# Transposing the rows of a softmax group on TensorE: plain fp32 transposes against rounded-fp32 products with an identity

## The chip, the cores and the metric

One core of one Trainium2 chip runs the whole program. The metric is the device time of one execution in microseconds. The kernel before took 1397.86 us (median of 3 runs, 1396.4 to 1399.81).

## The reference, cut to what matters

Eight batch elements of 512 x 512 floats pass through four residual layers. Only the third one, an attention with one extra key per query, touches the change.

```python
x = x + T[step] @ x                                  # layer 0
x = x + x @ W1[subject].T + b1[subject]              # layer 1
# layer 2, 16 heads of 32; seq1 = x, seq2 = the side input
q = ((seq2 + b_self) @ Wq + bq)                      # 512 queries
k = ((concat(seq1 + b_prev, seq2 + b_self)) @ Wk + bk)
v = (concat(seq1, seq2) @ Wv + bv)
score_prev = where(key < length, q . k[:512] * SCALE, -inf)
score_self = (q * k[512:]).sum(-1) * SCALE           # one self key per query
w = softmax(concat(score_prev, score_self))
x = x + (w[..., :-1] @ v[:512] + w[..., -1:] * v[512:]) @ Wo + bo
x = x + x @ W3[cat] + b3[cat]                        # layer 3
```

## The kernel before, in words

**Tiling.** P = 128 partitions, D = 512. A 512 x 512 matrix is C = 4 blocks of 128 rows. The program runs a body once per batch element: body(0), a loop over 1 to 6, body(7). Dense products use split fp32: each operand is held as a rounded high part and a rounded low part (type F32R, "rounded fp32"), and `product` (L404 to L408) issues three rounded matmuls, high x high (L406), high x low (L407), low x high (L408). Each of them is one matmul of 128 x 512 with a stationary operand of 128 columns.

**The attention.** Its 16 heads go in G = 4 groups of HG = 4 heads, so there are 32 groups in the program. In a group TensorE first makes the scores with queries on the partitions, two heads at a time (8 tiles, `max_tile`, L562), and VectorE takes the row maxima (L1086) and the negated maximum of the row including the self score (L1091), which it writes into `rows`. Then VectorE forms the argument of the self weight (L1099), ScalarE its exponential (L759), and VectorE splits that into a high part (L1105) and a low part (L1107). After this `rows` holds, per block of 128 queries, 13 columns: a one, four negated maxima, four high and four low parts of the self weights.

**The rows.** These 13 columns are needed as 13 rows, because the second pass computes the scores the other way round (keys on partitions, queries along the free dimension, `prob_tile`, L578) and takes the negated maximum as extra rows of the contraction. `transpose_rows` (L591 to L598) turns them: four `pe.transpose` (L597), one per block of 128 queries, with the 13 columns as stationary operand and the 128 x 128 identity as moving operand, into the PSUM bank `pv`. VectorE copies the 13 x 512 result to `qst` (L1114), then its first 5 rows to two more heads (L1117, twice), and ScalarE to the fourth head (L772). The first tile of `prob_tile` waits for L1114 and the first L1117, the second tile for the other L1117 and for L772. ScalarE takes exponentials of the tiles (L780), and `weigh` (L617) multiplies them with the values.

**What sets the order.** Every engine's order is written out by hand; engines meet through counting semaphores. On TensorE `body` (from L663) puts chunks of dense products between the attention's instructions (`beside_next`; a chunk is the three matmuls of `product`). Behind the eight max tiles stand `tail` = 4 or 5 chunks (none in the last body's last group), then `transpose_rows`, then `behind` = 2 chunks (0 in that last group), then `prob_tile` 0 and 1. On VectorE the order around the copy differs by group: in group 0 `split_k` (L1076, which waits for ScalarE's L742) stands between L1107 and L1114; in group 3 `sum_x1` (L1039) does, except in the last body; in groups 1 and 2 nothing does. In group 3 the chunks behind the transposes are of the next element's layer 0, and their first matmul waits for `sum_x1` of a bank (L424 to L425).

**Types.** `rows` is declared as plain fp32, and L1091 and L1105 write it through a rounded view; L1107 and the memset of the ones write it plain. The identity stands in `cst` as plain fp32, beside `blocks` and `ones`. A second constant, `selw`, is loaded into a free part of `probs` and rounded once by ScalarE into `selw_r` (L914), which signals `selw_ready`. `bias_columns` (L509 to L515) uses the corner `ident[0:2, 0:2]` for eight tiny transposes in the first body.

Of the kernel before, what the change touches and what calls it, by code (L numbers as in the profile page):

```python
# [25 lines left out]
F32 = mybir.dt.float32  # L26
F32R = mybir.dt.float32r
I32 = mybir.dt.int32
ALU = mybir.AluOpType
ACT = mybir.ActivationFunctionType  # L30
AX = mybir.AxisListType

P = 128
B = 8
D = 512
C = D // P
DH = 32
G = 4
HG = P // DH
# [6 lines left out]
ROWS = 1 + 3 * HG  # L46
# [15 lines left out]
def build(nc, x_blk, xT, Tt, w1_blk, b1, seqT, wq, wk, wv, wo, bq, bk, bv, bo, b_prev, b_self,  # L62
          w3_blk, b3, steps, subjects, lengths, cats, consts, sels, selw, iota, out):
    with ExitStack() as ctx:
        def sb(name, shape, dt=F32):
            return ctx.enter_context(nc.sbuf_tensor(name, shape, dt))

        def sem(name):
            return ctx.enter_context(nc.semaphore(name))
# [15 lines left out]
        v_sb = sb("v_sb", [P, C, D])  # L85
        probs = sb("probs", [P, C, HG, D])
# [3 lines left out]
        q_lo = sb("q_lo", [P, D], F32R)  # L90
        k_lo = sb("k_lo", [P, D], F32R)
        vself = sb("vself", [P, 2, D])
        cst = sb("cst", [P, P + HG + DH])
        ident, blocks, ones = cst[:, 0:P], cst[:, P:P + HG], cst[:, P + HG:]
        selw_r = sb("selw_r", [P, P], F32R)
        mx = sb("mx", [P, C, HG])
        arg = sb("arg", [P, C, HG])
        rows = sb("rows", [P, C, ROWS])
        negm = rows[:, :, 1:1 + HG]
        bcol = sb("bcol", [P, 7, C])  # L100
        BQ, BKSELF, BK, BV, BO, B1, B3 = range(7)
# [12 lines left out]
        pv = ctx.enter_context(nc.psum_tensor("pv", [P, D], F32))  # L114
        ms = ctx.enter_context(nc.psum_tensor("ms", [P, D], F32))
        nself = pv[:, 0:C * HG].rearrange("p (c h) -> p c h", h=HG)
        eself = pv[:, C * HG:2 * C * HG].rearrange("p (c h) -> p c h", h=HG)
# [30 lines left out]
        arg_ready, eself_ready = sem("arg_ready"), sem("eself_ready")  # L148
        ehi_ready, elo_ready, ones_set = sem("ehi_ready"), sem("elo_ready"), sem("ones_set")
        rowsT_ready, rows_in, last_row_in = sem("rowsT_ready"), sem("rows_in"), sem("last_row_in")  # L150
        selw_ready, wb_ready, u_ready = sem("selw_ready"), sem("wb_ready"), sem("u_ready")
# [7 lines left out]
        def wait(eng, s, value):  # L159

            if not (isinstance(value, int) and value <= 0):
                eng.wait_ge(s, value)
# [62 lines left out]
        def cols(m):  # L225
            return slice(P * m, P * m + P)
# [5 lines left out]
        def _(sp):  # L232
# [139 lines left out]
                stage(m, flat(x_blk[0:1, m]), None, 0)  # L372
                start_xt(m)
            for dst, src in ((len_i[:, :], lengths), (vself[0:B, 0, :], iota), (cst[:, :], consts),
                             (probs[0:HG, 1].rearrange("p h n -> p (h n)"), sels), (probs[:, 2, 0, 0:P], selw),
                             (bvec[:, 0, :], b_self), (bvec[:, 1, :], b_prev),
                             (bcol[:, BQ], bq), (bcol[:, BKSELF], bk), (bcol[:, BK], bk),
                             (bcol[:, BV], bv), (bcol[:, BO], bo)):
                sp.dma_start(dst, src).then_inc(consts_in, 16)
# [23 lines left out]
        def _(pe):  # L403
# [105 lines left out]
            def bias_columns(n):  # L509

                pe.wait_ge(bias_kept, n + 1)
                wait(pe, bias_ready, n)
                for c in range(C):
                    mm = pe.transpose(ms[:, 2 * c:2 * c + 2], v_sb[0:2, n, cols(c)], ident[0:2, 0:2])
                mm.then_inc(bias_mm, 1)  # L515

            def out_order(step):
# [10 lines left out]
            def body(i, last):  # L528
# [7 lines left out]
                if at_start(i):  # L536
                    bias_columns(0)
                    bias_rows(1)
                for kc in range(C):
                    key(i, 0, kc)  # L540
                if at_start(i):
                    bias_columns(1)
# [48 lines left out]
                def transpose_rows(g):  # L591

                    group = G * i + g
                    pe.wait_ge(ones_set, 1)
                    pe.wait_ge(elo_ready, group + 1)
                    for c in range(C):
                        mm = pe.transpose(pv[0:ROWS, cols(c)], rows[:, c, :], ident)  # L597
                    mm.then_inc(rowsT_ready, 1)  # L598

                def spread_self(g):  # L600
# [62 lines left out]
                for g in range(G):  # L663
                    between, tail, behind, first, close = shares[g]
                    max_tile(g, 0)
                    for t in range(1, TILES):
                        beside_next(between[t - 1])
                        if t == 1:
                            self_scores(g)
                            if g:  # L670
                                begin_sums(g - 1)
                        if t == TILES - 1 and g:
                            sums(g - 1)
                        max_tile(g, t)
                    beside_next(tail)
                    transpose_rows(g)
                    beside_next(behind)
                    prob_tile(g, 0)
                    prob_tile(g, 1)
                    beside_next(first)  # L680
                    prob_tile(g, 2)
                    prob_tile(g, 3)
                    weigh(g, 0)
                    prob_tile(g, 4)
                    prob_tile(g, 5)
                    weigh(g, 1)
                    prob_tile(g, 6)
                    spread_self(g)
                    prob_tile(g, 7)
                    weigh(g, 2)  # L690
                    beside_next(close)
                    weigh(g, 3)
# [21 lines left out]
        def _(act):  # L714
# [79 lines left out]
            def x1_hi_block(m):  # L794
                act.wait_ge(x1_sum, m + 1)
                act.activation(x1h[:, m], v_sb[:, m], ACT.Copy).then_inc(x1_hi, 1)
# [114 lines left out]
                        hi(x2_s[:, 0, kc], raw_t(0, kc), t_hi)  # L911
            act.wait_ge(consts_in, 12 * 16)
            act.activation(bvs[:, 0], bvec[:, :, :].rearrange("p v c -> p c v"), ACT.Copy).then_inc(bvs_hi, 1)
            act.activation(selw_r[:, :], probs[:, 2, 0, 0:P], ACT.Copy).then_inc(selw_ready, 1)  # L914
            x1_hi_block(2)
            body(0, False)
            with act.Fori(1, B - 1) as i:
# [82 lines left out]
        def _(dve):  # L1000
# [79 lines left out]
            def max_tile(i, g, t):  # L1080

                group, c, h0 = G * i + g, t // 2, 2 * (t % 2)
                n = TILES * group + t + 1
                dve.wait_ge(m_ready, n)
                wait(dve, negm_ready, n - TILES)
                dve.tensor_reduce(mx[:, c, h0:h0 + 2], sc[t % 2][:, :, :], AX.X, ALU.max).then_inc(red_ready, 1)  # L1086
                if t == 0:
                    dve.wait_ge(ss_ready, group + 1)
                    wait(dve, rowsT_ready, group)
                dve.wait_ge(red_ready, n)  # L1090
                dve.scalar_tensor_tensor(out=negm[:, c, h0:h0 + 2].bitcast(F32R), in0=mx[:, c, h0:h0 + 2], scalar=-1.0,  # L1091
                                         in1=nself[:, c, h0:h0 + 2], op0=ALU.mult, op1=ALU.min).then_inc(negm_ready, 1)

            def self_argument(i, g):

                group = G * i + g
                dve.wait_ge(negm_ready, TILES * (group + 1))
                wait(dve, eself_ready, group)
                dve.tensor_tensor(arg[:, :, :], negm, nself, ALU.subtract).then_inc(arg_ready, 1)  # L1099

            def split_self(i, g):

                group = G * i + g
                dve.wait_ge(eself_ready, group + 1)
                dve.tensor_copy(rows[:, :, 1 + HG:1 + 2 * HG].bitcast(F32R), eself).then_inc(ehi_ready, 1)  # L1105
                dve.wait_ge(ehi_ready, group + 1)
                dve.tensor_tensor(rows[:, :, 1 + 2 * HG:], eself, rows[:, :, 1 + HG:1 + 2 * HG], ALU.subtract  # L1107
                                  ).then_inc(elo_ready, 1)

            def spread_rows(i, g):  # L1110
# [35 lines left out]
            def body(i, last):  # L1146
# [23 lines left out]
                for g in range(G):  # L1170
                    for t in range(TILES):
                        max_tile(i, g, t)
                        if g == G - 1 and not last and t == 3:
                            sum_x1(i + 1, 0)
                    self_argument(i, g)
                    split_self(i, g)
                    if g == G - 1 and not last:
                        sum_x1(i + 1, 1)
# [49 lines left out]
            def small_constants():  # L1228
# [6 lines left out]
                dve.wait_ge(bvs_hi, 1)  # L1235
                dve.tensor_tensor(bvs[:, 1], bvec[:, :, :].rearrange("p v c -> p c v"), bvs[:, 0].bitcast(F32),
                                  ALU.subtract).then_inc(bvs_lo, 1)
            dve.memset(rows[:, :, 0:1], 1.0).then_inc(ones_set, 1)
            for kc in range(C):
                lo(x2_s[:, 1, kc], x2_s[:, 0, kc], kc, t_hi, kc + 1, t_lo)  # L1240
            for m in range(C):
# [62 lines left out]
```

## Time and profile before

| | |
|---|---|
| median of the runs, us | 1397.86 |
| time of the profiled execution, us | 1400.51 |
| its span, us | 1398.7 |
| TensorE busy | 1357.2 us, 97% |
| VectorE, ScalarE, GpSimd busy | 57%, 42%, 41% |
| mean granted TensorE clock | 0.994 of full |

All times are of one execution, measured by the hardware profiler. "PE" is TensorE's matmuls, "PEld" its weight loads, "DVE" VectorE, "ACT" ScalarE, "POOL" GpSimd. A matmul's duration runs from its start to the modelled end of its results, and consecutive matmuls overlap; how many of them TensorE gets through is read from the distance between starts.

### The profile page before, as it was taken

To read this page: it belongs to the slowest core of one execution; us is meant where nothing else is said; L and a number is where in the kernel's file an instruction comes from. 1 tells how busy PE (TensorE), PEld (TensorE's weight loads), DVE (VectorE), ACT (ScalarE), POOL (GpSimd) and SP (SyncE) were. 2 spreads that over 40 slices of the span, in tenths; PEclk is the share of its full clock that TensorE was granted. 3 is DMA by queue.
4 is the path that set the end of the run, shared out by engine and by line. 5 is a ranking of instruction groups with operands and counts; after the bars stand their busy time and mean duration, and the time that the engine had idled before them with its cause. 6 is when DMAs were issued, how large, how long until landed. Compare 5 with 4: busy or idle time off the path is not lost.

```text
span 1398.7 us, 18807 instructions
## 1 busy us (share of the span) xinstructions
PE 1357.2 (97%) x6368; PEld 902.3 (65%) x6368; DVE 791.0 (57%) x1243; ACT 583.6 (42%) x855; POOL 566.6 (41%) x240
## 2 busy tenths in 40 slices
PE   7999999999999999999999999999999999999988
PEld 5666568655785557755587565866658666686645
DVE  4366644666455665456654566546764567536653
ACT  4344542454325534254343544434443344523442
POOL 4145450445404644046440563316623255324432
PEclk9999999999999999999999999999999999999989
DMA  6555533653347522565236562363634537243440
GB/s 208 117 137 71 140 121 47 99 80 125 106 55 107 92 101 98 72 96 107 81 106 80 79 150 68 93 90 52 150 105 73 80 45 165 90 77 48 65 116 30
DMA packets 68889, 133.66 MB, mean 96 GB/s; under 512 B 10783, under 2 KB 11039, under 8 KB 66480
## 3 DMA queue, kind: packets, MB, share of 16 engines
q1 hardware_dynamic: 68856, 133.24, 46.1%
q8 instruction: 19, 0.31, 0.1%
q14 instruction: 14, 0.11, 0.0%
HBM read 72.34 MB, written 10.54 MB: 59 GB/s over the span
## 4 chain that ended last, share of the span: by engine, by line
PE 77%; DVE 8%; ACT 8%; issue 4%; POOL 2%; DMA 0%; ACTq 0%; SPq 0%; DVEq 0%
PE gb L406 16%; PE gb L407 15%; PE gb L408 15%; PE sc L562 8%; PE pv L617 7%; PE sc L578 6%; DVE mx L1086 6%; ACT probs L780 6%; PE ms L635 3%; PE pv L588 2%; PE sc L406 1%; ACT at_s L792 1%; PE sc L407 1%; PE sc L408 1%; POOL probs L942 1%
## 5 line engine op out<-in xcount | busy, mean ns | idle before, releaser
L942 POOL TENSOR_TENSOR probs<-probs 128x2048 f32<-128x2048 f32 x80 | 367.3, 4600 | 378.3 <-PE pv L617 376.4
L1086 DVE TENSOR_REDUCE mx<-sc 128x2 f32<-128x1024 f32 x256 | 313.4, 1224 | 133.2 <-PE sc L562 130.2
L780 ACT ACTIVATE probs<-sc 128x1024 f32<-128x1024 f32 x256 | 246.6, 1024 | 41.4 <-PE sc L578 41.4
L578 PE MATMUL sc<-qst,kst 101*128 101x512 f32 x512 | 174.7, 436 | 13.2 <-ACT probs L780 7.0
L562 PE MATMUL sc<-kst,qst 97*128 97x512 f32 x512 | 171.4, 416 | 1.2 <-DVE mx L1086 1.1
L578 PEld LDWEIGHTS sc<-qst,kst 101*128 101x128 f32 x512 | 83.2, 191 | 121.7 <-ACT probs L780 102.7
L939 POOL TENSOR_TENSOR q_lo<-q_f,q_hi 128x512 fp32r<-128x512 f32 x24 | 30.8, 1283 | 302.5 <-ACT q_f L734 302.2
L617 PE MATMUL pv<-probs,v_sb 128*32 128x512 f32 x1024 | 137.6, 609 | 2.7 <-ACT probs L780 2.7
L562 PEld LDWEIGHTS sc<-kst,qst 97*128 97x128 f32 x512 | 88.2, 188 | 69.2 <-issue 29.0
L926 POOL TENSOR_TENSOR qst<-raw,kst 128x512 fp32r<-128x512 f32 x32 | 41.7, 1323 | 119.1 <-ACT kst L724 119.1
L749 ACT ACTIVATE vself<-gb 128x512 f32<-128x512 f32 x32 | 19.1, 598 | 164.1 <-PE gb L408 164.1
L1124 DVE TENSOR_TENSOR vself<-ms,vself 128x512 f32<-128x512 f32 x32 | 22.1, 691 | 109.9 <-PE ms L606 109.9
L1058 DVE SCALAR_TENSOR_TENSOR xres<-gb,bcol,xres 128x512 f32<-128x512 f32 x48 | 35.4, 750 | 53.9 <-PE gb L408 53.9
L732 ACT ACTIVATE q_hi<-gb,bcol 128x512 fp32r<-128x512 f32 x32 | 22.0, 688 | 99.5 <-PE gb L408 95.3
L406 PE MATMUL gb<-x_s,wblk 128*128 128x512 f32 x128 | 53.1, 415 | 8.0 <-DVE x_s L1003 7.9
L818 ACT ACTIVATE x_s<-sc 128x512 fp32r<-128x512 f32 x32 | 19.1, 598 | 95.3 <-DVE sc L1050 95.3
L765 ACT ACTIVATE ms<-ms 128x512 f32<-128x512 f32 x32 | 18.6, 582 | 92.9 <-PE ms L635 92.9
L617 PEld LDWEIGHTS pv<-probs,v_sb 128*32 128x32 f32 x1024 | 20.2, 108 | 54.4 <-issue 41.8
L1131 DVE TENSOR_TENSOR vself<-pv,vself 128x512 f32<-128x512 f32 x32 | 22.0, 689 | 57.1 <-PE pv L617 57.1
L1138 DVE TENSOR_TENSOR ms<-ms,vself 128x512 f32<-128x512 f32 x32 | 22.2, 694 | 55.9 <-ACT ms L767 55.7
L406 PE MATMUL gb<-ts_s,wq_s 128*128 128x512 f32 x128 | 50.9, 398 | 2.7 <-POOL ts_s L952 2.7
L406 PE MATMUL gb<-ts_s,wk_s 128*128 128x512 f32 x128 | 52.6, 411 | 0.0
(156 smaller groups left out, 2863.9 us busy)
## 6 DMA issues: line engine op xcount, KB each, us to landing
qst<-q_hi SPq DMA_DIRECT2D x64, 256.0 KB
kst<-k_hi SPq DMA_DIRECT2D x64, 256.0 KB
ts_s<-wo_parts SPq DMA_DIRECT2D x16, 1024.0 KB, 5.8
raw<-in_w_blk SPq DMA_DIRECT2D x36, 256.0 KB, 2.6
raw<-in_Tt SPq DMA_DIRECT2D x32, 256.0 KB, 5.4
qst<-q_lo SPq DMA_DIRECT2D x32, 256.0 KB
kst<-k_lo SPq DMA_DIRECT2D x32, 256.0 KB
out_t<-xres SPq DMA_DIRECT2D x32, 256.0 KB, 2.0
```

The costliest lines, as they stand in the source:

```text
L406: pe.matmul(dst, lhs(0), rhs(0), start=start, stop=False)
L407: pe.matmul(dst, lhs(0), rhs(1), start=False, stop=False)
L408: return pe.matmul(dst, lhs(1), rhs(0), start=False, stop=stop)
L562: mm = pe.matmul(sc[t % 2][:, j], qst[0:K_MAX, slot, h0 + j, cols(c)], kst[0:K_MAX, slot, h0 + j, :], start=True, stop=True)
L578: mm = pe.matmul(sc[t % 2][:, j], kst[0:K_ALL, slot, h0 + j, cols(c)], qst[0:K_ALL, slot, h0 + j, :], start=True, stop=True)
L617: mm = pe.matmul(pv[row:row + DH, :], v_sb[:, c, P * g + row:P * g + row + DH], probs[:, c, h], start=(c == 0), stop=(c == C - 1), tile_po ...
L635: mm = pe.matmul(ms[row:row + DH, :], ones, probs[:, c, h], start=False, stop=last_part, tile_position=(0, row))
L780: act.activation(probs[:, t // 2, 2 * (t % 2):2 * (t % 2) + 2], sc[t % 2][:, :, :], ACT.Exp).then_inc(probs_ready, 1)
L926: pool.tensor_tensor(dst, raw[:, slot], hi_part.bitcast(F32), ALU.subtract).then_inc(ready, 1)
L942: pool.tensor_tensor(probs[:, c], probs[:, c], probs[:, other], ALU.add).then_inc(ready, 1)
L1058: dve.scalar_tensor_tensor(out=xres[:, m], in0=gb[m % 2][:, :] if bank is None else bank, scalar=bcol[:, bias, m:m + 1], in1=xres[:, m], o ...
L1086: dve.tensor_reduce(mx[:, c, h0:h0 + 2], sc[t % 2][:, :, :], AX.X, ALU.max).then_inc(red_ready, 1)
```

## The change

The four plain transposes of `transpose_rows` become four matmuls with the same operands and shapes, both operands now of the rounded type. The data arrives rounded: `rows` is declared F32R, so L1107's low part and the ones are written accordingly. The identity moves from `cst` to the constant that ScalarE rounds once: `selw` is 256 columns wide and holds the selector and the identity, and `sel_r` takes both. TensorE therefore waits for `selw_ready` in two more places. The transposes of `bias_columns` stay transposes and read the identity through a plain view.

```diff
-        cst = sb("cst", [P, P + HG + DH])
-        ident, blocks, ones = cst[:, 0:P], cst[:, P:P + HG], cst[:, P + HG:]
-        selw_r = sb("selw_r", [P, P], F32R)
+        cst = sb("cst", [P, HG + DH])
+        blocks, ones = cst[:, 0:HG], cst[:, HG:]
+        sel_r = sb("sel_r", [P, 2 * P], F32R)
+        selw_r, ident = sel_r[:, 0:P], sel_r[:, P:]
-        rows = sb("rows", [P, C, ROWS])
+        rows = sb("rows", [P, C, ROWS], F32R)
...
             def bias_columns(n):
                 pe.wait_ge(bias_kept, n + 1)
+                pe.wait_ge(selw_ready, 1)
...
-                    mm = pe.transpose(ms[:, 2 * c:2 * c + 2], v_sb[0:2, n, cols(c)], ident[0:2, 0:2])
+                    mm = pe.transpose(ms[:, 2 * c:2 * c + 2], v_sb[0:2, n, cols(c)], ident[0:2, 0:2].bitcast(F32))
...
                     pe.wait_ge(ones_set, 1)
+                    pe.wait_ge(selw_ready, 1)
                     pe.wait_ge(elo_ready, group + 1)
                     for c in range(C):
-                        mm = pe.transpose(pv[0:ROWS, cols(c)], rows[:, c, :], ident)
+                        mm = pe.matmul(pv[0:ROWS, cols(c)], rows[:, c, :], ident, start=True, stop=True)
...
-            act.activation(selw_r[:, :], probs[:, 2, 0, 0:P], ACT.Copy).then_inc(selw_ready, 1)
+            act.activation(sel_r[:, :], probs[:, 2, 0, 0:2 * P], ACT.Copy).then_inc(selw_ready, 1)
...
-                dve.tensor_tensor(rows[:, :, 1 + 2 * HG:], eself, rows[:, :, 1 + HG:1 + 2 * HG], ALU.subtract
+                dve.tensor_tensor(rows[:, :, 1 + 2 * HG:], eself, rows[:, :, 1 + HG:1 + 2 * HG].bitcast(F32), ALU.subtract
```

## Rows read from the trace of the kernel before

**Rows 1.** The page: TensorE's busy time; granted clock in 40 slices of the span.

```profile
PE 1357.2 (97%) x6368; PEld 902.3 (65%) x6368; DVE 791.0 (57%) x1243; ACT 583.6 (42%) x855; POOL 566.6 (41%) x240
...
PEclk9999999999999999999999999999999999999989
```

**Rows 2.** The page: the chain that ended last, shares of the span by line.

```profile
PE gb L406 16%; PE gb L407 15%; PE gb L408 15%; PE sc L562 8%; PE pv L617 7%; PE sc L578 6%; DVE mx L1086 6%; ACT probs L780 6%; PE ms L635 3%; PE pv L588 2%; PE sc L406 1%; ACT at_s L792 1%; PE sc L407 1%; PE sc L408 1%; POOL probs L942 1%
```

**Rows 3.** Instructions of L597: durations min/median/max in ns; who waited (us, times).

```profile
L597 PEld LDWEIGHTS pv<-cst,rows x128: 90/92/94, 82.2 to 1354.1; 128*13 128x13 f32 x128
L597 PE MATMUL pv<-cst,rows x128: 269/271/273, 82.4 to 1354.3; 128*13 128x128 f32 x128
...
  DVE qst L1114: 14.9, 24
```

**Rows 4.** The same view of L588 and L617 (plain products) and L606 (rounded product).

```profile
L588 PE MATMUL pv<-cst,q_f x256: 167/253/253, 69.3 to 1342.0; 128*128 128x4 f32 x128
...
L617 PE MATMUL pv<-probs,v_sb x1024: 592/617/1062, 87.7 to 1368.6; 128*32 128x512 f32 x171
...
L606 PE MATMUL ms<-qst,selw_r x32: 389/395/398, 91.4 to 1365.9; 109*128 109x512 f32 x32
```

**Rows 5.** The chain of waits in order of time (start, length): two rounded products.

```profile
236.48 0.47 PE sc L562 x2
```

**Rows 6.** Timeline (start, length in us), group 1 of body 1.

```profile
278.71 0.60 PE L597 MATMUL pv<-cst,rows 128*13 128x128 f32 x4
...
279.34 0.68 DVE L1114 CAST qst<-pv 13x512 fp32r<-13x512 f32 x1 [0.78 <-PE pv L597]
279.37 0.40 PE L407 MATMUL gb<-ts_s,wk_s 128*128 128x512 f32 x1
...
280.06 0.63 ACT L772 ACTIVATE qst<-qst 5x512 fp32r<-5x512 f32 x1 [1.27 <-DVE qst L1114]
280.06 0.77 DVE L1117 CAST qst<-qst 5x512 fp32r<-5x512 f32 x2
...
280.30 0.40 PE L408 MATMUL gb<-ts_s,wk_s 128*128 128x512 f32 x1
280.62 1.18 PE L578 MATMUL sc<-qst,kst 101*128 101x512 f32 x4
```

**Rows 7.** Timeline, group 0 of body 1.

```profile
251.04 0.60 PE L597 MATMUL pv<-cst,rows 128*13 128x128 f32 x4 [0.18 <-DVE rows L1107]
251.31 0.75 DVE L1076 SCALAR_TENSOR_TENSOR k_lo<-gb,bcol,k_hi 128x512 fp32r<-128x512 f32 x1 [0.41 <-ACT k_hi L742]
...
252.64 0.40 PE L408 MATMUL gb<-ts_s,wk_s 128*128 128x512 f32 x1
...
253.36 1.19 PE L578 MATMUL sc<-qst,kst 101*128 101x512 f32 x4 [0.32 <-DVE qst L1117]
```

**Rows 8.** Timeline, group 3 of the same element.

```profile
337.23 0.69 DVE L1039 TENSOR_TENSOR raw<-gb,raw 128x512 f32<-128x512 f32 x1
...
337.44 0.60 PE L597 MATMUL pv<-cst,rows 128*13 128x128 f32 x4 [0.30 <-DVE rows L1107]
...
338.07 0.47 PE L406 MATMUL gb<-x_s,wblk 128*128 128x512 f32 x1
338.08 0.68 DVE L1114 CAST qst<-pv 13x512 fp32r<-13x512 f32 x1 [0.16 <-PE pv L597]
...
338.80 0.76 DVE L1117 CAST qst<-qst 5x512 fp32r<-5x512 f32 x2
...
339.53 1.09 PE L578 MATMUL sc<-qst,kst 101*128 101x512 f32 x4
```

**Rows 9.** Timeline, group 3 of the last body.

```profile
1355.76 2.07 PE L578 MATMUL sc<-qst,kst 101*128 101x512 f32 x4 [1.24 <-DVE qst L1117]
```

**Rows 10.** Instructions of L914.

```profile
L914 ACT ACTIVATE selw_r<-probs x1: 295/295/295, 17.9 to 17.9; 128x128 fp32r<-128x128 f32 x1
```

**Rows 11.** Timeline near 46 us: first use of the identity.

```profile
46.09 0.58 PE L514 MATMUL ms<-cst,v_sb 2*128 2x2 f32 x4
```

More of the change, by code:

```diff
@@ L374, in _ @@
             for dst, src in ((len_i[:, :], lengths), (vself[0:B, 0, :], iota), (cst[:, :], consts),
-                             (probs[0:HG, 1].rearrange("p h n -> p (h n)"), sels), (probs[:, 2, 0, 0:P], selw),
+                             (probs[0:HG, 1].rearrange("p h n -> p (h n)"), sels), (probs[:, 2, 0, 0:2 * P], selw),
                              (bvec[:, 0, :], b_self), (bvec[:, 1, :], b_prev),
@@ L1090, in max_tile @@
                 dve.wait_ge(red_ready, n)
-                dve.scalar_tensor_tensor(out=negm[:, c, h0:h0 + 2].bitcast(F32R), in0=mx[:, c, h0:h0 + 2], scalar=-1.0,
+                dve.scalar_tensor_tensor(out=negm[:, c, h0:h0 + 2], in0=mx[:, c, h0:h0 + 2], scalar=-1.0,
                                          in1=nself[:, c, h0:h0 + 2], op0=ALU.mult, op1=ALU.min).then_inc(negm_ready, 1)
@@ L1098, in self_argument @@
                 wait(dve, eself_ready, group)
-                dve.tensor_tensor(arg[:, :, :], negm, nself, ALU.subtract).then_inc(arg_ready, 1)
+                dve.tensor_tensor(arg[:, :, :], negm.bitcast(F32), nself, ALU.subtract).then_inc(arg_ready, 1)
             def split_self(i, g):
@@ L1104, in split_self @@
                 dve.wait_ge(eself_ready, group + 1)
-                dve.tensor_copy(rows[:, :, 1 + HG:1 + 2 * HG].bitcast(F32R), eself).then_inc(ehi_ready, 1)
+                dve.tensor_copy(rows[:, :, 1 + HG:1 + 2 * HG], eself).then_inc(ehi_ready, 1)
                 dve.wait_ge(ehi_ready, group + 1)
-                dve.tensor_tensor(rows[:, :, 1 + 2 * HG:], eself, rows[:, :, 1 + HG:1 + 2 * HG], ALU.subtract
+                dve.tensor_tensor(rows[:, :, 1 + 2 * HG:], eself, rows[:, :, 1 + HG:1 + 2 * HG].bitcast(F32), ALU.subtract
                                   ).then_inc(elo_ready, 1)
@@ L1237, in small_constants @@
                                   ALU.subtract).then_inc(bvs_lo, 1)
-            dve.memset(rows[:, :, 0:1], 1.0).then_inc(ones_set, 1)
+            dve.memset(rows[:, :, 0:1].bitcast(F32), 1.0).then_inc(ones_set, 1)
             for kc in range(C):
@@ L1275 @@
     selw = np.concatenate([np.zeros((K_ALL, P)), pick, np.zeros((P - K_SELF, P))], 0)
-    consts = np.concatenate([np.eye(P), -np.tile(np.eye(HG), (DH, 1)), np.ones((P, DH))], 1)
+    selw = np.concatenate([selw, np.eye(P)], 1)
+    consts = np.concatenate([-np.tile(np.eye(HG), (DH, 1)), np.ones((P, DH))], 1)
     sels = np.kron(np.eye(HG), np.ones((1, D)))
```

## The prediction

> **What bounds the kernel now.** I read the page's engine line first: TensorE is busy 97% of the span at the full granted clock, so its 2.4 GHz level holds throughout and no clock effect has to be priced [rows 1]. The chain of waits says the same by line: the three lines of the dense products alone make 46% of the span, the attention's products most of the rest, and two stretches belong to others, the maxima on VectorE (L1086, 6%) and the exponentials on ScalarE (L780, 6%) [rows 2]. L597 is not among the lines named there. So TensorE's stream is the bound, and the question is what the four small instructions of each of the 32 groups take of it, and which engine is late just behind them.
>
> Then the instructions of L597: 128 of them, one record each, 271 ns from start to end, with a 92 ns load of 13 columns, and VectorE's copy L1114 is what sat idle for them, 24 times, 14.9 us in all [rows 3]. That second number counts the copy's idle time and isn't the price of the transposes.
>
> **The pace of a transpose.** Durations of plain fp32 records lie on one line: 167 ns at the least for 4 columns (L588), 271 for 128 (L597), 592 for 512 (L617) [rows 3, 4]. That is (271-167)/124 = 0.84 and (592-271)/384 = 0.84 ns per moving column, two cycles at 2.4 GHz. Plain products leave two records for each (L588 has 256 records for 32 x 4 products), a transpose leaves one. The timeline agrees: from the first transpose's start (278.71) to the start of the second dense matmul behind it (279.37) are 0.66 us [rows 6]; a dense rounded matmul goes at 0.47/2 = 0.235 us [rows 5], which leaves 0.425 for the four, 106 ns each (128 x 0.84 = 107).
>
> **The pace of a rounded product of 128 columns.** The trace of before has none: every rounded product in it has 512 columns. By duration, (395-167)/508 = 0.45 ns per column, one cycle [rows 4]. Carried to 128 columns: length 167 + 124 x 0.45 = 223 ns; distance between starts 0.235 - 384 x 0.45 = 0.062 us, or, if the 22 ns by which 0.235 exceeds 512 cycles (0.213) is a cost of each product, 0.053 + 0.022 = 0.075. I take 0.070. The load can't be the limit: it is of 13 columns and takes the same place as now, where it already fits under a pace of 106 ns.
> Per group: 4 x (0.106 - 0.070) = 0.144 us of TensorE's stream, and the last result is there after 3 x 0.070 + 0.223 = 0.43 us in place of 0.60, 0.17 earlier.
> Bounds. Below: 4 x (0.106 - 0.062) = 0.18, plus 0.075, should the first dense matmul behind the four become as short as the others (0.47 against 0.40 long, [rows 6, 8]): 0.25 gained. Above: the rate of a plain product, two records or four cycles per column, 4 x 0.107 = 0.43 us lost per group; and at the farthest each 128-column product holds the array as long as a 512-column one, 4 x (0.235 - 0.106) = 0.52 lost. I take the middle value because the nearest row in kind (rounded type, one record) has one cycle per column, and nothing in these rows gives a short product another rate.
>
> **Which groups feel it.** Three patterns, eight groups each, or sixteen.
> Groups 1 and 2 (16 groups): the copy L1114 starts 0.03 us after the transposes end, having been idle 0.78; it releases L772 and L1117 at 280.06; the first L578 comes at 280.62, 0.32 after the last dense matmul's start (280.30), so TensorE's own two chunks and the copies arrive almost together [rows 6]. Both move earlier, the one by 0.144, the other by 0.17; the smaller counts. 16 x 0.144 = 2.3 us.
> Group 0 (8 groups): the transposes end at 251.64, but VectorE is in L1076 till 252.06 and copies only then; TensorE later sits 0.32 us for L1117 [rows 7]. A gain here falls wholly into that idle time: 0. What is late next is L1076, behind ScalarE's L742.
> Group 3 (7 groups, elements 0 to 6): the transposes end at 338.04; the first dense matmul behind them (338.07) waits on L1039, which ends at 337.92, by the code's wait for that sum, and TensorE's next stretch then leads to L578 at 339.53 while the first L1117 was done near 339.2 [rows 8]. Worth 0.
> Group 3 of the last body: nothing dense stands behind, L578 has waited 1.24 us for the copy chain [rows 9]; the full 0.17.
> Sum: 2.3 + 0.17 = 2.5 us.
>
> **The rest of the change.** L1107's result becomes rounded, as L1105's is now, with as many elements, 0. The extra wait on `selw_ready` in each group stands ahead of the wait for the low parts, and its signal is 60 us old in the first group; queued behind it are only the transposes, which wait for L1107 in any case (0.30 idle in [rows 8]): 0, and at most 0.05 x 17, about 1 us, if it can't be handled in that idle time (my bound, a third of the 0.18 to 0.30 us of idle time before L597 in [rows 7, 8], rounded down). L914 doubles its width once, 0.295 us at 17.9 us [rows 10], so at most another 0.3 us once. The first use of the identity is at 46.09, 28 us later [rows 11]: the new wait there is free, and the two constants' transfers (one narrower, one wider) likewise.
>
> **The sum.** The profiled execution took 1400.5 us (span 1398.7, 1.8 around it); minus 2.5 is 1398.0. The median of the runs shown lies 2.65 below that execution, so in the median's terms 1397.86 - 2.5 = 1395.4. I round to 1395.6, for a little of the wait's cost.
>
> **A rule against it.** The records say that the transpose has half the records of a plain product at an equal rate per record: a plain product in its place would cost twice as much [rows 3, 4]. The Trainium skill (Perfetto Trace Analysis, "Transposes") says that a logical transpose should be issued as a transpose and not as a standard matmul, since transposes have logic that skips the arithmetic. By that rule the time goes up; by the rows for rounded products of 512 columns it goes down. No run so far shows a rounded product of 128, so the rule is a rival with its own chance.
>
> **Rivals.**
> (a) A short rounded product runs at the plain product's rate, four cycles per column; the skill's rule comes true. For it: all rounded products seen have 512 columns, so a fixed or a short-product cost would not have shown beyond the 22 ns. Against it: the single record and 0.45 ns per column. It decides as soon as a product takes more than 0.106 us. Price: groups 1 and 2 pay in full, 16 x 0.43 = 6.9. Group 3: the four would hold the array till 337.44 + 0.85 = 338.29 in place of the start at 338.07, less 0.02: 0.2 us, and the copies come 0.43 later, 339.2 + 0.43 + 0.1 of signal, about where L578 then starts: 7 x 0.2 = 1.4, and 0.43 for the last one. Group 0: the results come at 252.07, as L1076 ends, and the chunks end at 252.64 + 0.235 + 0.43 = 253.30, before 253.36: 0 to 0.1 each, 0.4. Sum 9.1: 1407. With 0.235 per product: 16 x 0.52 + 7 x 0.3 + 0.5 + 8 x 0.1 = 11.7: 1409.6. Chance 0.30.
> (b) No change: the rounded product of 128 columns goes at 0.10 to 0.11 us, for instance because load and product of each pair don't overlap at this length (the 13-column load is 92 ns long, [rows 3]). 1397.9. Chance 0.17.
> (c) More than I count: the lower bound of 0.25 us in 17 groups, 4.2 us, 1393.6; or all 32 groups gain 0.14, since VectorE's order in groups 0 and 3 moves up too, 4.6 us, 1393.3. Against it: the idle times of [rows 7, 8]. Chance 0.10.
>
> **From these to the numbers.** The forecast has 0.43. What a measurement of this kernel tells from no change is about 0.2%, 2.8 us: the forecast's 2.3 lies just inside, so I count three quarters of it, 0.33, and (b) as within, 0.50; the other 0.10 and (c) as faster, 0.20; (a) as slower, 0.30. The forecast's own range is 1394 to 1397. The range of 8 in 10 has to take in most of (a), and ends at 1409.8, and reaches down to 1393.6; outside lie half of (c) and the strays of (a).
>
> **What the profile will show.** Right: L597 keeps 128 records of 128x128 with a length near 223 ns (not 271, not over 375); four in about 0.43 us; from the first to the second dense matmul behind them about 0.52 in place of 0.66; L1114's idle time in groups 1 and 2 near 0.61 in place of 0.78; the 0.32 before L578 in group 0 up by 0.1 and more; groups 0 and 3 as long as before. Wrong: 256 records, or lengths over 0.30 us, is (a); lengths of 271 is (b); shorter groups 0 or 3 is (c).

## The result

The changed kernel takes 1395.11 us in the median of 20 runs (1392.94 to 1399.85), the kernel before 1398.31 in the median of 20. The ratio is 0.9978, 95% interval 0.997 to 0.9986: 3.1 us faster, 0.2% (3.2 us by the medians). Forecast were 1395.6 and a range of 1393.6 to 1409.8. Ratios here and below leave out two far slower executions, one of 2589 us (the kernel before) and one of 7447 us (plain products). The profiled execution took 1393.15 us with a span of 1391.3, which is 7.4 less than the span of before. Only a half of that is the change; the paragraph on the clock below says where the rest is.

The page of the changed kernel, lines that answer to [rows 1, 2] (line numbers from 97 on have moved by one to three: the four instructions are now L600, the copy L1117, the two further copies L1120, the key split L1079, `sum_x1` L1042, the probability tiles L580):

```profile
PE 1345.9 (97%) x6368; PEld 897.5 (65%) x6368; DVE 791.6 (57%) x1243; ACT 583.7 (42%) x855; POOL 567.9 (41%) x240
...
PE gb L407 16%; PE gb L408 15%; PE gb L409 15%; PE sc L564 7%; DVE mx L1089 7%; PE pv L620 7%; PE sc L580 6%; ACT probs L783 6%; PE ms L638 3%; PE pv L590 2%; PE sc L407 1%; ACT at_s L795 1%; PE sc L408 1%; PE sc L409 1%; POOL probs L945 1%
```

As many instructions as before, and TensorE still 97% busy. Busy time by itself does not tell the saving. PE has 11.3 us less, but this figure holds the modelled ends of overlapping records, and the kernel before spent more time at the lower clock.

The instructions of L600 (durations min/median/max in ns; who waited), against [rows 3]:

```profile
L600 PEld LDWEIGHTS pv<-sel_r,rows x128: 90/92/95, 79.9 to 1348.1; 128*13 128x13 f32 x128
L600 PE MATMUL pv<-sel_r,rows x128: 218/222/227, 80.1 to 1348.2; 128*13 128x128 f32 x128
...
  DVE qst L1117: 10.5, 17
```

One record per product, 222 ns long where the transpose had 271, the load the same 92 ns. The copy now waits for them 17 times instead of 24: the seven that are gone are the group 3 copies of elements 0 to 6, which now wait for nothing but VectorE's own work.

The timeline of the changed kernel (start, length in us), group 1 of body 1, against [rows 6]:

```profile
275.79 0.40 PE L600 MATMUL pv<-sel_r,rows 128*13 128x128 f32 x4
...
276.03 0.44 PE L407 MATMUL gb<-ts_s,wk_s 128*128 128x512 f32 x1
...
276.23 0.69 DVE L1117 CAST qst<-pv 13x512 fp32r<-13x512 f32 x1 [0.58 <-PE pv L600]
276.31 0.39 PE L408 MATMUL gb<-ts_s,wk_s 128*128 128x512 f32 x1
...
276.95 0.77 DVE L1120 CAST qst<-qst 5x512 fp32r<-5x512 f32 x2
...
277.24 0.40 PE L409 MATMUL gb<-ts_s,wk_s 128*128 128x512 f32 x1
277.50 0.95 PE L580 MATMUL sc<-qst,kst 101*128 101x512 f32 x3
```

Four products in 0.40 us: (0.40 - 0.222)/3 = 0.059 us from start to start, where transposes had (0.60 - 0.271)/3 = 0.110 by the same reading. From the four's start to L580 are 277.50 - 275.79 = 1.71 us; before it was 280.62 - 278.71 = 1.91.

Group 0 and group 3, against [rows 7, 8]:

```profile
248.16 0.40 PE L600 MATMUL pv<-sel_r,rows 128*13 128x128 f32 x4 [0.20 <-DVE rows L1110]
...
248.42 0.75 DVE L1079 SCALAR_TENSOR_TENSOR k_lo<-gb,bcol,k_hi 128x512 fp32r<-128x512 f32 x1 [0.41 <-ACT k_hi L745]
...
249.20 0.68 DVE L1117 CAST qst<-pv 13x512 fp32r<-13x512 f32 x1
...
250.47 0.72 PE L580 MATMUL sc<-qst,kst 101*128 101x512 f32 x2 [0.47 <-DVE qst L1120]
...
333.87 0.69 DVE L1042 TENSOR_TENSOR raw<-gb,raw 128x512 f32<-128x512 f32 x1
334.09 0.40 PE L600 MATMUL pv<-sel_r,rows 128*13 128x128 f32 x4 [0.32 <-DVE rows L1110]
334.59 0.68 DVE L1117 CAST qst<-pv 13x512 fp32r<-13x512 f32 x1
334.71 0.47 PE L407 MATMUL gb<-x_s,wblk 128*128 128x512 f32 x1 [0.22 <-DVE raw L1042]
...
336.17 1.09 PE L580 MATMUL sc<-qst,kst 101*128 101x512 f32 x4
```

In group 0 TensorE is through earlier and idles 0.47 us for the copies instead of 0.32. In group 3 the first dense matmul behind the four starts 0.84 us after `sum_x1` starts, in both kernels (334.71 - 333.87; 338.07 - 337.23), and the probability tiles 2.30 us after it (336.17 - 333.87; 339.53 - 337.23). The shorter products only add idle time before that matmul. Both gains are swallowed on the spot: the four instructions had cover, time that is waited for anyway.

**From copy to copy.** A reading that the clock hardly touches is the distance from one copy of the transposed rows to the next. Medians over elements 1 to 6, worked out from the starts of the 32 copies in each trace (the first number is to group 0's copy from group 3's of the element before):

| kernel | to group 0 | to 1 | to 2 | to 3 | an element |
|---|---|---|---|---|---|
| before | 84.25 | 27.25 | 28.03 | 30.68 | 170.21 |
| after | 84.38 | 27.03 | 27.81 | 30.54 | 169.76 |

The 0.22 in each of the stretches to groups 1 and 2 stay. Group 3's copy comes 0.14 early, but TensorE's stream behind it does not, so the stretch to the next group 0 is longer by as much. From the first to the last copy the trace has 1267.84 us against 1271.51: 3.7 less, of which 0.5 lie in body 0, 6 x 0.46 in the loop and 0.4 in the last body, with the last group's 0.18.

**The clock.** The other 3.7 us between the two profiled executions lie ahead of the first copy and behind the last. Windows of 5 us (busy times, granted clock, share and rate of DMA), kernel before:

```profile
45.00:50.00 5.00, 5.00 (x16) 1.82 (x16) 1.53 (x4) 1.26 (x2) 0.00 (x0) 0.50 0.47 136
...
1355.00:1360.00 5.00, 3.98 (x8) 2.16 (x8) 2.01 (x5) 3.58 (x5) 0.00 (x0) 0.50 0.15 59
1360.00:1365.00 5.00, 5.00 (x21) 1.57 (x20) 0.46 (x1) 3.21 (x4) 0.00 (x0) 0.53 0.00 0
```

and after:

```profile
45.00:50.00 5.00, 5.00 (x24) 2.69 (x25) 2.21 (x5) 1.27 (x2) 0.00 (x0) 1.00 0.50 139
...
1350.00:1355.00 5.00, 4.74 (x16) 2.00 (x15) 1.40 (x2) 4.08 (x5) 0.00 (x0) 0.50 0.01 2
1355.00:1360.00 5.00, 5.00 (x33) 1.82 (x25) 0.69 (x1) 3.55 (x5) 1.82 (x1) 0.92 0.00 0
```

At 45 us before was at half clock (1.2 GHz) and after at full (2.4), and before's first copy comes 2.46 us later (83.06 against 80.60). Near the end both fall to half, before for longer: 1.3 us more from the last copy to the end of the span. The length of such stretches differs between executions of one kernel: a second trace of the changed kernel has 0.62 of the full clock from 1355 to 1360 us where this one has 0.92, and 44.06 us from the last copy to the end against 42.86. Executions of the kernel before (31, run beside the first set of experiments) with a mean clock of 0.996 or more took 1397.4 us in the mean, those at 0.991 or 0.992 took 1400.2, those between took 1399.8. In the same three classes the changed kernel (32 executions) took 1394.0, 1397.9 and 1396.0. So at like clock the change is worth 3.4, 3.8 and 2.3 us.

### The profile page after: what moved, and what is told of

The parts are those of the page before. It is cut to its first block, busy times and chain, and to the rows that moved or that the text cites. A ratio compares the mean times of both kernels' runs of the same rounds, so it can differ in the third digit from the quotient of the medians.

```text
span 1391.3 us, 18808 instructions
## 1 busy us (share of the span) xinstructions
PE 1345.9 (97%) x6368; PEld 897.5 (65%) x6368; DVE 791.6 (57%) x1243; ACT 583.7 (42%) x855; POOL 567.9 (41%) x240
## 4 chain that ended last, share of the span: by engine, by line
PE 75%; DVE 10%; ACT 8%; issue 5%; POOL 2%; DMA 0%; SPq 0%; ACTq 0%; DVEq 0%
PE gb L407 16%; PE gb L408 15%; PE gb L409 15%; PE sc L564 7%; DVE mx L1089 7%; PE pv L620 7%; PE sc L580 6%; ACT probs L783 6%; PE ms L638 3%; PE pv L590 2%; PE sc L407 1%; ACT at_s L795 1%; PE sc L408 1%; PE sc L409 1%; POOL probs L945 1%
## 5 line engine op out<-in xcount | busy, mean ns | idle before, releaser
L580 PE MATMUL sc<-qst,kst 101*128 101x512 f32 x512 | 173.7, 434 | 14.2 <-ACT probs L783 9.2
L580 PEld LDWEIGHTS sc<-qst,kst 101*128 101x128 f32 x512 | 82.8, 190 | 121.2 <-ACT probs L783 101.4
L407 PE MATMUL gb<-x_s,kst 128*128 128x512 f32 x128 | 50.5, 395 | 2.1 <-issue 2.1
```

Source lines behind the costliest of these rows:

```text
L407: pe.matmul(dst, lhs(0), rhs(0), start=start, stop=False)
L580: mm = pe.matmul(sc[t % 2][:, j], kst[0:K_ALL, slot, h0 + j, cols(c)], qst[0:K_ALL, slot, h0 + j, :], start=True, stop=True)
```

## The experiments

Unless it says otherwise each kernel is the changed one with the edit shown. Ratios are to the kernel before on the same chip, with the 95% interval.

### Types and places without the product

```diff
-                        mm = pe.matmul(pv[0:ROWS, cols(c)], rows[:, c, :], ident, start=True, stop=True)
+                        mm = pe.transpose(pv[0:ROWS, cols(c)], rows[:, c, :].bitcast(F32), ident.bitcast(F32))
```

> Everything of the change stays (rounded rows, identity beside the selector, the extra waits on selw_ready) except the product: the four instructions of a group are transposes again, read through plain views. Theory A, the pace of the four instructions is the whole effect: same as before, ratio 0.9995 to 1.0005, records of 271 ns, copy L1117 idle 24 times for about 14.9 us. Rival B, the gain comes from the surroundings (the types, the place of the identity, the one-off width, the start of the first body): ratio near 0.998, with records of 271 ns.

Measured: 1397.66 us, ratio 1.0 (0.999 to 1.0009); 170.20 us an element, against 170.21 of before. Instructions of L600:

```profile
L600 PE MATMUL pv<-sel_r,rows x128: 269/271/273, 79.9 to 1351.7; 128*13 128x128 f32 x128
```

The rounded rows, the moved identity and the extra wait cost and bring nothing: 0.01 us per element by the copies, within 0.1% by the times. This run too has its first copy at 80.50, early like the changed kernel's, so the late start of before's trace is not what the change removed.

### Products in two groups of four

```diff
+                        if g in (1, 2):      # the other run: g in (0, 3)
                             mm = pe.matmul(pv[0:ROWS, cols(c)], rows[:, c, :], ident, start=True, stop=True)
+                        else:
+                            mm = pe.transpose(pv[0:ROWS, cols(c)], rows[:, c, :].bitcast(F32), ident.bitcast(F32))
```

> Rounded products in groups 1 and 2 of each element, transposes in groups 0 and 3. Theory A, only groups without cover gain: 16 x 0.20 us = 3.2 us, 1395.1, ratio 0.9977, all of the change's gain but that of the last group. Rival C, every group gains alike (3.2 us over 32 groups, 0.1 each): 1.6 us, ratio 0.9989. Rival B: nothing to choose, about 0.998 here and in the next one too.

> The counterpart: rounded products in groups 0 and 3, transposes in groups 1 and 2. Theory A: only the last element's group 3 has no cover, 0.2 us, ratio 0.9999, within 0.9993 to 1.0003; idle time before the first probability tile of group 0 grows from 0.32 to about 0.47 us. Rival C: 1.6 us, ratio 0.9989. Rival B: 0.998.

> The changed kernel once more, on the same chip as the three others: ratio 0.9978 as measured, 0.997 to 0.9986. If theory A holds, the two halves (groups 1 and 2, groups 0 and 3) add up to it. The granted clock of each execution beside its time shows how much of the 7.4 us between the two profiled executions is a stretch at the lower clock and not the change: I expect some 3.5 us of it.

| kernel | us | ratio | to group 0 | to 1 | to 2 | to 3 | an element |
|---|---|---|---|---|---|---|---|
| products in 1 and 2 | 1394.58 | 0.9971 (0.996 to 0.9982) | 84.21 | 27.01 | 27.84 | 30.69 | 169.75 |
| products in 0 and 3 | 1398.60 | 0.9999 (0.9989 to 1.0009) | 84.37 | 27.22 | 28.00 | 30.56 | 170.15 |
| the change again | 1394.50 | 0.997 (0.996 to 0.9979) | 84.36 | 27.00 | 27.83 | 30.57 | 169.76 |

Groups 1 and 2 carry the whole of it, 0.46 us per element. The 64 products in groups 0 and 3 are as fast as the others (a median of 222 ns against 223) and bring 0.06 us per element. This rules out both the surroundings and an equal gain in every group; for the latter the distances decide, since the interval of the run with groups 0 and 3 just reaches the 0.9989 which that rival gave.

### Plain fp32 products

```diff
-                        mm = pe.matmul(pv[0:ROWS, cols(c)], rows[:, c, :], ident, start=True, stop=True)
+                        mm = pe.matmul(pv[0:ROWS, cols(c)], rows[:, c, :].bitcast(F32), ident.bitcast(F32), start=True, stop=True)
```

> The four instructions are plain fp32 products of the same shapes (the rounded bits read as plain fp32). Theory A, rows of the kernel before: two records for each, two cycles per column and record, so 8 records and 0.85 us per group against 0.425 for transposes and 0.24 for rounded products. Against the kernel before: groups 1 and 2 pay 16 x 0.43, group 3 7 x 0.2 and 0.43 once, group 0 0 to 0.1 each: 9.1 us slower, ratio 1.0065, against the changed kernel 12.5 slower. Rival D, plain products of 13 stationary columns are cheaper than that because their two passes overlap: under 4 us slower, ratio under 1.003.

> The plain fp32 products once more, with more executions. Its first four lay between 1412.3 and 1422.0 us, 19 us over the kernel before by ratio, while from the first to the last copy of the profiled execution there were only 14.3 more, 10.9 of them the four instructions' own (1.36 per element). Reading K, the steady cost is 11 to 13 us and the rest is stretches at the lower clock and one gap of 1.8 us at a loop's start, which come and go: fastest executions near 1410, ratio 1.010 to 1.012. Reading L, the cost is really 19 us and the profiled execution was a lucky one: ratio 1.0139 again, fastest not under 1412.

Measured: 1416.67 us, ratio 1.0139 (1.0114 to 1.0164), and the second time 1.0135 (1.0112 to 1.0159), fastest 1414.9. Its instructions and one group of its timeline:

```profile
L600 PE MATMUL pv<-sel_r,rows x256: 269/272/421, 80.0 to 1366.4; 128*13 128x128 f32 x128
...
278.49 1.03 PE L600 MATMUL pv<-sel_r,rows 128*13 128x128 f32 x8
```

Two records for each product, (1.03 - 0.272)/7 = 0.108 us each: the price of the instruction is as the rows of before had it, 0.43 us per group more than transposes. What it did to the time was under-estimated, 9.1 us expected and about 19 measured; the ratio and the fastest execution are those of reading L. From copy to copy an element takes 171.56 us, 1.35 more than before (0.42, 0.51 and 0.47 to groups 1, 2 and 3, nothing given back to group 0): 10.8 in all. Group 3 pays in full, where 0.2 had been counted: eight records of 0.108 us outlast the time that `sum_x1` covers. At the start of the loop's second pass, the first that the loop jumps back to, both profiled executions have a gap that before lacks, here of the second (the chain of waits in order of time):

```profile
381.04 0.76 DVE xres L1061
381.81 0.53 issue
382.33 0.49 PE gb L407
```

The stretch between the copies around it is longer than the others by 1.3 us in this one, by 1.8 in the other. From first copy to last the two have 13.6 and 14.3 us more than before. The remaining few us are not placed: other executions of this kernel lay up to 1422 us at a mean clock of 0.992, and whether it meets more stretches at half clock than the kernel before is open.

### The four instructions four times over

```diff
-                    for c in range(C):
+                    for c in 4 * list(range(C)):
```

> Each group's four rounded products are issued four times over (the same results written again), 12 more per group: the price of one by itself. Theory A, 0.059 us each (from the copy's idle time, 0.40 less 0.222, over 3): groups 1 and 2 pay 12 x 0.059 = 0.71 us each over the changed kernel, 11.3 together; group 0 has about 0.5 us of cover and pays 0.2 to 0.3, group 3 has 0.2 and pays about 0.5: 4 + 2 and 0.7 once: 17 us over the changed kernel, 1412, ratio against before 1.010. Rival E, a short rounded product takes as much as a load and a product one behind the other (0.145 us) once the queue is full: 12 x 0.145 x 32 = 50 us more at most, ratio 1.03.

> The same with transposes, 12 more per group. Theory A, 0.106 us each: 12 x 0.106 = 1.27 us per group, 16 in full = 20.4; group 0 pays 1.27 - 0.35 = 0.9, group 3 1.27 - 0.2 = 1.1: 7.4 + 8.6: 36 us over the kernel before, ratio 1.026. Against the run with rounded products that is 12 x 0.047 x 32 = 18 us plus the change's own 3.2. Rival F, transposes and rounded products have the same pace in a row and differ only in how they begin and end: the two fourfold runs are within 5 us of each other.

| kernel | us | ratio | to group 0 | to 1 | to 2 | to 3 |
|---|---|---|---|---|---|---|
| 16 products | 1417.41 | 1.0124 (1.0106 to 1.0141) | 84.81 | 27.75 | 28.55 | 31.22 |
| 16 transposes | 1439.82 | 1.0291 (1.0275 to 1.0307) | 85.72 | 28.53 | 29.33 | 32.00 |

Timelines, of the products and then of the transposes (10 of whose records stand in a piece):

```profile
282.30 1.12 PE L600 MATMUL pv<-sel_r,rows 128*13 128x128 f32 x16
```

```profile
282.77 1.25 PE L600 MATMUL pv<-sel_r,rows 128*13 128x128 f32 x10
```

(1.12 - 0.222)/15 = 0.060 and (1.25 - 0.273)/9 = 0.109 us each. By the distance between copies the same: (27.75 - 27.03)/12 = 0.060 against (28.53 - 27.25)/12 = 0.107. The two fourfold runs are 22 us apart, so rival F falls, and E with it (16 x 0.145 would have been 2.3 us per group). The products' run was some 21 us over the changed kernel by the ratios (1.0124 less 0.9974) where 17 were expected: the cost to group 0 was put at 0.2 to 0.3 and is 0.45 (84.81 - 84.36), that to group 3 at 0.5 and is 0.65 (31.22 - 30.57).

### A quarter of the width

```diff
-                        mm = pe.matmul(pv[0:ROWS, cols(c)], rows[:, c, :], ident, start=True, stop=True)
+                        for s in range(0, P, DH):
+                            mm = pe.matmul(pv[0:ROWS, P * c + s:P * c + s + DH], rows[:, c, :], ident[:, s:s + DH],
+                                           start=True, stop=True)
```

> Each rounded product of 128 columns is cut into four of 32 columns, so 16 per group, each with its own load of 13 columns. Theory I, one cycle per column and 5 ns for each product (0.059 for 128 columns less 0.053): 0.019 each, 0.30 us per group against 0.24, L1117 idle some 0.64 us in groups 1 and 2 in place of 0.58. Rival J, each product can't be shorter than its load's share (13 columns and the 22 ns seen beyond 512 cycles in long products, 0.033): 0.53 us per group, idle 0.88, and 5 us on the whole time.

One execution, 1399.81 us. Its instructions, one group, and the start of its loop's second pass in the chain:

```profile
L601 PE MATMUL pv<-sel_r,rows x512: 177/178/179, 79.9 to 1354.6; 128*13 128x32 f32 x171
...
276.29 0.57 PE L601 MATMUL pv<-sel_r,rows 128*13 128x32 f32 x16
...
374.33 0.50 issue
374.83 0.49 PE gb L407
```

(222 - 178)/96 = 0.46 ns per column, again one cycle. The spacing is (0.57 - 0.178)/15 = 0.026 us, between I (0.019) and J (0.033): at 32 columns something other than the columns sets it. The Trainium skill (TensorE: Matmul & The Clock Gate, "Wait — 56ns, not 53.3ns?") puts the distance from start to start at no less than about 25 ns however few the columns; the 26 measured here agree. In the same section the Trainium skill has 55.6 ns for 128 columns at full clock, near the 59 here.

### The cover in group 0 taken away

```diff
-                    if g == 0:
-                        split_k(i, 1)
                     spread_rows(i, g)
-                    if 0 < g < G - 1:
+                    if g < G - 1:
                         split_k(i, g + 1)
```

> The changed kernel, with VectorE's order in group 0 altered: the rows are copied (L1117 and the two L1120) before split_k, where they stand behind it now. Theory A, the cover in group 0 is split_k's wait for k_hi: the copy starts at the transposes' end, 0.6 us earlier, TensorE's 0.47 us of idle time before the first probability tile goes, 8 x 0.45 = 3.6 us less than the changed kernel: 1391.5, ratio 0.995 against before. Rival G: the later split_k (by 1.6 us) is waited for by TensorE's next self values (k_split) and by the stacking of group 1's keys, and takes it back: ratio 0.998 or worse.

> The kernel with VectorE's new order in group 0, but with the four transposes back in every group. It tells how much of that run's further gain is the order and how much is the product, which had no worth in group 0 as long as the cover stood. Theory A: the order alone takes 0.4 us from each element (170.2 us from copy to copy of before become 169.8), ratio 0.9977 against before; with the products it was 169.15, so the products are then worth 0.65 per element, 0.2 in each of groups 0, 1 and 2, where they were worth 0.45. Rival H, the order alone gives 0.6 per element and the products still nothing in group 0: 169.6, ratio 0.9965.

> The same as copy_first, on the same chip as its counterpart with transposes: ratio 0.9942 to 0.995, 169.15 us per element from copy to copy; 5 us below the counterpart by theory A (8 x 0.65), 3.6 by rival H.

| kernel | us | ratio | to group 0 | an element |
|---|---|---|---|---|
| new order, products | 1391.40 | 0.9942 (0.9928 to 0.9956) | 83.73 | 169.15 |
| the same again | 1390.25 | 0.9943 (0.9929 to 0.9957) | 83.81 | 169.23 |
| new order, transposes | 1397.13 | 0.999 (0.9981 to 0.9999) | 83.81 | 169.78 |

The columns are as above. The timeline of the new order with products, group 0 of body 1:

```profile
248.94 0.45 PE L407 MATMUL gb<-ts_s,wk_s 128*128 128x512 f32 x1
249.14 0.68 DVE L1117 CAST qst<-pv 13x512 fp32r<-13x512 f32 x1 [0.58 <-PE pv L600]
...
250.41 1.19 PE L580 MATMUL sc<-qst,kst 101*128 101x512 f32 x4
250.66 0.75 DVE L1079 SCALAR_TENSOR_TENSOR k_lo<-gb,bcol,k_hi 128x512 fp32r<-128x512 f32 x1
```

The copy now waits 0.58 us for the products, as in groups 1 and 2, and L580 follows with no idle time before it. This version beats both kernels, by 8 us and by 4 to 5 (against the changed kernel 3.6 had been expected). The order by itself takes 0.43 us from an element; in time that was 0.1%, less than the 0.23% expected. The products on top of it take 0.55 to 0.63 from an element, about three groups' worth, where without the new order they took 0.45, two groups' worth: with the cover gone they count in group 0 too. By the medians the two kernels with the new order are 6.9 us apart, where 5 were expected. The clock accounts for most of both misses in time, for the run with transposes had more of its executions at a low mean clock (2 of 11 at 0.996 or more, against 13 of 17 of the kernel before and 3 of 6 of the run with products). Within the three classes of mean clock used above, with few executions in each, the order by itself is worth 2.2 to 3.3 us, and the products on top of it 4.9 to 5.7. The key split now starts 1.7 us later behind the four products. That costs little, so rival G falls: TensorE's waits for it add up to 2.1 us in the trace of the new order (7 times), and the element is shorter all the same.

## Why the prediction was right, point by point

- **What bounds.** Right: TensorE is 97% busy in both, and the gain is exactly where neither it nor VectorE had cover.
- **The clock.** Here the prediction read too much into its row. It said that the full clock holds throughout and needs no price, but the mean is 0.994, the row has a slice with an 8, and before's trace is at half clock from 45 to 50 us and again from 1355 to 1360. The forecast is a difference of two kernels and did not suffer by it; the comparison of two single executions does, by 3.7 us here.
- **The pace of a transpose.** Put at 0.106 us; 0.107 to 0.110 measured, by itself as well.
- **The pace of the short product.** The nearest row in kind, one cycle per column, was the right one: length forecast 223 ns, measured 222. The spacing was taken as 0.070 between 0.062 and 0.075 and is 0.059 to 0.060, below the lower end: the 22 ns beyond the columns that a 512-column product with a load of 128 columns shows do not come with a load of 13. So the last result is there after 0.40 us, not 0.43. That the short load is the reason is an inference; no run varied it.
- **TensorE's stream.** From the four's start to the second dense matmul behind them 0.52 us were forecast and 0.52 are there (275.79 to 276.31), 0.14 less than before. This agreement is partly luck: with the measured spacing the prediction's sum would be 4 x 0.059 + 0.235 = 0.47. The missing 0.05 lies behind the four, where the first dense matmul takes 0.28 us to the next start (276.03 to 276.31) and not 0.235; why is not shown.
- **Which of two paths counts.** Here the step failed that said "the smaller counts", 0.144 us per group. The one that counts is the one that comes last, and that was the copies' path. In before the first of L1117's two copies, 0.42 us long by the row below, ends at 280.06 + 0.42 = 280.48. In group 0, where L578 waits for that copy, it starts 0.13 later (252.81 + 0.42 = 253.23, and 253.36). So the copies let it start at 280.61, and it began at 280.62, while TensorE's own stream was free at 280.30 + 0.235 = 280.54 [rows 6, 7]. The earlier last result was therefore worth its full 0.20, until TensorE's stream and the copies arrive together, which they nearly do in the changed kernel (277.24 + 0.235 = 277.48 against 277.50). The term should have been 16 x 0.20 = 3.2, not 2.3; with the last group 3.4 us. Measured were 3.1 by the ratio and 3.7 between the copies. Which path comes last is read from the timelines; no edit moved one of them alone.

```profile
L1117 DVE CAST qst<-qst x64: 416/422/424, 83.8 to 1355.6; 5x512 fp32r<-5x512 f32 x64
```

- **The number.** The time came closer than the gain did. Forecast was a gain of 2.3 us from 1397.86, and measured were 3.2 between medians. The median of the kernel before was itself 0.45 us higher in 20 runs than in the 3 that the prediction had, which hides half of the error.
- **Group 0.** Forecast 0, its idle time up by 0.1 and more; it went from 0.32 to 0.47 and the element gained nothing there.
- **Group 3.** Forecast 0, as it is, and for the reason given: the dense matmul behind the four starts with `sum_x1`. That the copy by itself comes 0.14 earlier was not said.
- **The extra wait and the moved constants.** 0, as forecast; the run with types and places alone shows it.
- **The rivals.** (a) had the right price for the instruction it names, 0.43 per group, but the rounded product is not that instruction. The time that a kernel with such products takes was put at 1407 and is about 1417: group 3 pays 0.47 and not 0.2, a gap comes at the loop's second pass, and a few us are not placed. (b), no change, is out by the interval and by the length of 222 ns. (c), more than counted: its size was partly right (0.20 where 0.144 stood) and its mechanisms, the dense matmul's shorter load and groups 0 and 3, were not: that matmul is 0.44 long now instead of 0.48, and the half-and-half runs show nothing in groups 0 and 3.
- **The rule against it.** The Trainium skill (Perfetto Trace Analysis, "Transposes") would have a transpose issued as a transpose. For plain fp32 the runs bear it out: product 8 x 0.108, transposes 4 x 0.109. For data that is already rounded the choice between a rounded product and a plain fp32 transpose goes the other way, 4 x 0.060 against 4 x 0.107, and there the measurement decides. A transpose with rounded operands was not run: the edit changes both the kind of instruction and its type, and whether a rounded transpose would have the short pace too is open.

## What to carry to other kernels

Data that is split or rounded anyway can be transposed by a rounded product with an identity: 0.060 us for 128 columns against 0.107 for a plain fp32 transpose, if both operands are written rounded (shown for a stationary operand of 13 columns). What a shorter instruction is worth is decided by the path that comes last behind it, read group by group; half of these instructions had cover and brought nothing. When the cover is found, it is worth a look by itself. Per element the new order alone gave 0.43 us, the products alone 0.45, both together 0.98 to 1.06, which is 8 us of the whole time: the order also lets the products of group 0 count.

## What had not been expected of the hardware

- Part of the scatter between executions of this kernel comes from short stretches at half clock at about the same places (near 45 us, and from 1345 us on, after TensorE had been busy only 1.3 of 5 us, 1345 to 1350 in the changed kernel). Near 45 us the fall is not tied to that alone: the changed kernel kept the full clock after 2.1 busy of 5 us (40 to 45), the kernel before lost it in the same stretch with 2.7. A mean clock of 0.992 instead of 0.996 goes with some 3 to 4 us, and two profiled executions can differ by more than a change of 0.2% is worth.
- With many more instructions on TensorE in the loop's body (16 in place of 4 per group), the first matmul of the second, third and fourth of the loop's six passes comes after an "issue" gap of 0.35 to 0.55 us that the changed kernel hasn't got. In the run with a quarter of the width the waits of that matmul's line put down to "issue" are

```profile
PE gb L407 <- issue: 3.6, 12, 0.5
```

against 2.1 us in 8 waits in the changed kernel, and its stretch to group 0 is 84.84 us against 84.38. Why is not shown.
